# Renewing the scaling of one half beside its own iterations, taking the mixing logits from rows without their mean removed, and new orders at the begin, in layer 1's first steps and at the bridge

## The chip, the cores and the metric

The kernel runs on one core of a Trainium2 chip, as one launch. The core has five engines with queues of their own: TensorE (PE in the profile), VectorE (DVE), ScalarE (ACT), GpSimd (POOL) and SyncE (SP), which here only starts transfers. They meet in semaphores. Weights and activations are in HBM, tiles in SBUF (128 partitions), and the results of matrix products in PSUM, of which this kernel uses eight banks of 128 by 512 fp32: six called `ring`, two called `scores`. The metric is the device time of one launch in microseconds (us).

## The reference

Sixteen sequences of 64 tokens, 512 wide, run through two layers. In short:

```python
x = x + xattn0(layernorm(x), ctx)          # 32 heads of 128, 8 key/value groups, biases, no mask
x = x + ffn0(layernorm(x))                 # base product + 8 gated experts of rank 16
x = x + xattn1(layernorm(x), ctx, ctx)     # same heads, rotary tables taken by position, key mask
x = x + ffn1(layernorm(x))                 # below

def ffn1(x):                               # x is [tokens, 4 streams of 128]
    x_norm = x * rsqrt(mean(x * x) + RMS_EPS)
    H_res  = sinkhorn_log(x_norm @ W_res.T + H_res_base)       # 4 x 4 for each token
    H_pre  = softmax(x_norm @ W_pre.T + H_pre_base)
    H_post = softmax(x_norm @ W_post.T + H_post_base)
    H_res  = (1 - g) * I + g * H_res
    y      = einsum('tnc,tn->tc', x_streams, H_pre) @ W_branch
    return einsum('tij,tjc->tic', H_res, x_streams) + einsum('tc,tn->tnc', y, H_post)

def sinkhorn_log(logits):                  # Z = logits / 0.1, 50 times:
    u = -logsumexp(Z + v[..., None, :], -1)
    v = -logsumexp(Z + u[..., :, None], -2)
    return exp(Z + u[..., :, None] + v[..., None, :])
```

## The kernel before

The 1024 tokens are 8 tiles of 128, in two halves of four tiles. Each fp32 product is made of three products of rounded parts (`split_product`, L507 to L509): high by high, low by high, high by low. ScalarE makes a high part by a copy, and GpSimd (weights, L1265 and L1274) or VectorE (activations) subtracts it from the original to get the low part.

Attention goes in 16 steps for each layer. A step is one key/value group with its four query heads for one half. In a step TensorE makes the scores (L596), the values, the queries and keys of the next step, the output product of the step before (`project_out`), and at the end the product of probabilities with values, called pv here (L687). VectorE and ScalarE do the softmax meanwhile, with the multiplication by the inverse sums on GpSimd (L1307). In layer 0 a step is h of group g; in layer 1 steps 0 to 8 mostly do half 0 (step 1 does group 0 of half 1), and steps 9 to 15 do half 1.

In layer 1 a query head or the key is turned by the rotary tables in four operations: ScalarE copies the two halves of the partitions crosswise (`swap_halves`, L966 and L967), GpSimd multiplies this by the sine (L1289), VectorE multiplies the product itself by the cosine (L1523, `turn_qk`), and GpSimd adds the two (L1292, `turn_add`). GpSimd does two operations for each of the five products, and then the low parts of the weights.

Step 9 is the bridge (`bridge_halves`). There half 0 has its last output sums, and the kernel begins its last network for that half: mean and variance of each row of x, the row without its mean (`centre`, L1495), its transpose on TensorE (`turn_centred`, L821), a copy by ScalarE (L931), the product with the 24 mixing columns (`mix_logits`, L830), and the logits (`make_logits`, L1555). The 50 scaling iterations of half 0 run on VectorE between the operations of steps 10 to 15.

Half 1 gets its last sums behind step 15. Its 50 iterations then run on VectorE with nothing beside them but the mixing of half 0 on ScalarE and TensorE. An iteration is six levels of two small instructions (multiply the kernel matrix by the other side's factors, L2025; sum, L2027; reciprocal, L2028; then the same for the other side). The iterations are in a linear form, and twice, after 16 and after 32 of them, the kernel matrix is renewed: ScalarE takes logarithms of the factors (L1215), VectorE adds them to the log form (L2042 to L2044), ScalarE takes the exponential (L1199), and VectorE sets a factor to one (L2045). Only then does the next iteration start. The result sets `h_ready`, after which the last four tiles are mixed on ScalarE, TensorE, GpSimd and VectorE and written out.

The orders are written out by hand. Every engine works strictly in the order of its code.

## Time and profile before

| | us |
|---|---|
| median of 3 runs | 1213.37 (1211.72 to 1213.95) |
| profiled execution, its own time | 1215.57 |
| its span | 1213.8 |
| TensorE busy | 1141.2 (94%) |
| VectorE busy | 771.6 (64%) |
| GpSimd busy | 598.6 (49%) |
| ScalarE busy | 540.2 (45%) |
| chain that ended last: TensorE, GpSimd, VectorE, ScalarE | 71%, 11%, 8%, 3% of the span |

A row of the timeline gives the start, the duration in us, the engine, the line of the code, the operation, and output and inputs by name; xN says how many instructions are merged, and the bracket how long the engine was idle before and what ended that. A clock of 1.00 is TensorE's full 2.4 GHz.

### The profile page before, as it was taken

To read this page: it belongs to the slowest core of one execution; us is meant where nothing else is said; L and a number is where in the kernel's file an instruction comes from. 1 tells how busy PE (TensorE), PEld (TensorE's weight loads), DVE (VectorE), ACT (ScalarE), POOL (GpSimd) and SP (SyncE) were. 2 spreads that over 40 slices of the span, in tenths; PEclk is the share of its full clock that TensorE was granted. 3 is DMA by queue.
4 is the path that set the end of the run, shared out by engine and by line. 5 is a ranking of instruction groups with operands and counts; after the bars stand their busy time and mean duration, and the time that the engine had idled before them with its cause. 6 is when DMAs were issued, how large, how long until landed. Compare 5 with 4: busy or idle time off the path is not lost.

```text
span 1213.8 us, 20093 instructions
## 1 busy us (share of the span) xinstructions
PE 1141.2 (94%) x7060; PEld 897.2 (74%) x7060; DVE 771.6 (64%) x2079; ACT 540.2 (45%) x916; POOL 598.6 (49%) x378
## 2 busy tenths in 40 slices
PE   6999999999999999999989999999999999998762
PEld 4788888888888888777768888888877888876520
...
PEclk9999999999999999999989999999999999998886
...
DMA packets 59115, 70.94 MB, mean 58 GB/s; under 512 B 7088, under 2 KB 31280, under 8 KB 59056
## 3 DMA queue, kind: packets, MB, share of 16 engines
...
q10 hardware_dynamic: 576, 0.02, 0.0%
...
## 4 chain that ended last, share of the span: by engine, by line
PE 71%; POOL 11%; DVE 8%; issue 6%; ACT 3%; DMA 1%; POOLq 0%; SPq 0%; DVEq 0%
PE ring L507 20%; PE ring L509 20%; PE ring L508 20%; PE scores L596 4%; POOL rot L1289 4%; PE ring L687 3%; POOL wq_lo L1265 2%; POOL wo_lo L1265 2%; POOL q L1292 2%; DVE red L2027 1%; DVE fac L2028 1%; DVE sink_t L2025 1%; PE ring L612 1%; PE ring L891 1%; DMA wv_raw<-in_wkv 1%
## 5 line engine op out<-in xcount | busy, mean ns | idle before, releaser
L507 PE MATMUL ring<-z_hi,wq_hi 128*128 128x512 f32 x512 | 201.3, 393 | 1.9 <-DVE z_lo L1512 1.9
L507 PE MATMUL ring<-wo_hi,o_hi 128*128 128x512 f32 x496 | 197.4, 398 | 4.5 <-POOL wo_lo L1265 2.5
L509 PE MATMUL ring<-z_hi,wq_lo 128*128 128x512 f32 x512 | 200.4, 391 | 0.0
L508 PE MATMUL ring<-z_lo,wq_hi 128*128 128x512 f32 x512 | 200.3, 391 | 0.0
L509 PE MATMUL ring<-wo_hi,o_lo 128*128 128x512 f32 x496 | 194.1, 391 | 0.0
L508 PE MATMUL ring<-wo_lo,o_hi 128*128 128x512 f32 x496 | 193.7, 390 | 0.0
L1530 DVE TENSOR_TENSOR x<-ring,x 128x512 f32<-128x512 f32 x120 | 82.4, 688 | 134.9 <-PE ring L509 133.1
L1307 POOL TENSOR_TENSOR probs<-probs,row_inv_sb 128x512 f32<-128x512 f32 x64 | 66.0, 1053 | 198.6 <-DVE row_inv_sb L1705 198.6
L1265 POOL TENSOR_TENSOR wq_lo<-wq_raw,wq_hi 128x2048 fp32r<-128x2048 f32 x23 | 106.0, 4610 | 75.7 <-ACT wq_hi L949 75.7
L1265 POOL TENSOR_TENSOR wo_lo<-wo_raw,wo_hi 128x2048 fp32r<-128x2048 f32 x22 | 101.6, 4618 | 77.2 <-ACT wo_hi L949 77.2
L1073 ACT ACTIVATE o_hi<-ring 128x512 fp32r<-128x512 f32 x128 | 65.8, 599 | 140.4 <-PE ring L687 138.5
L507 PEld LDWEIGHTS ring<-z_hi,wq_hi 128*128 128x128 f32 x512 | 97.0, 189 | 22.9 <-DVE z_lo L1512 2.1
L508 PEld LDWEIGHTS ring<-z_lo,wq_hi 128*128 128x128 f32 x512 | 96.8, 189 | 20.3 <-issue 0.2
L509 PEld LDWEIGHTS ring<-z_hi,wq_lo 128*128 128x128 f32 x512 | 96.7, 189 | 20.2
L507 PEld LDWEIGHTS ring<-wo_hi,o_hi 128*128 128x128 f32 x496 | 93.4, 188 | 24.3 <-issue 3.7
L1729 DVE TENSOR_TENSOR o_lo<-ring,o_hi 128x512 fp32r<-128x512 f32 x128 | 81.2, 683 | 45.8 <-ACT o_hi L1073 45.8
L509 PEld LDWEIGHTS ring<-wo_hi,o_lo 128*128 128x128 f32 x496 | 93.5, 188 | 20.3
L508 PEld LDWEIGHTS ring<-wo_lo,o_hi 128*128 128x128 f32 x496 | 93.7, 189 | 18.7
L1289 POOL TENSOR_TENSOR rot<-rot,sin 128x512 f32<-128x512 f32 x80 | 104.1, 1301 | 6.7 <-ACT rot L967 6.7
L1523 DVE TENSOR_TENSOR rot<-ring,cos 128x512 f32<-128x512 f32 x80 | 55.2, 691 | 76.2 <-ACT rot L967 76.2
L1723 DVE TENSOR_TENSOR probs_t_lo<-scores,probs_t_hi 128x512 fp32r<-128x512 f32 x64 | 41.5, 683 | 96.7 <-ACT probs_t_hi L1030 96.7
L1013 ACT ACTIVATE probs<-probs 128x512 f32<-128x512 f32 x64 | 39.6, 632 | 114.4 <-DVE probs L1688 114.2
...
## 6 DMA issues: line engine op xcount, KB each, us to landing
...
```

The lines of the kernel that those rows point to most:

```text
L507: pe.matmul(dst, hi_a[c], hi_b[c], start=(c == 0), stop=False)
L508: pe.matmul(dst, hi_a[c], lo_b[c], start=False, stop=False)
L509: last = pe.matmul(dst, lo_a[c], hi_b[c], start=False, stop=stop and c == n - 1)
L596: mm = pe.matmul(scores[quad(i), f, kh * GH * S:(kh + 1) * GH * S], k[:, at:at + BLK], q_by_seq[:, seq].rearrange("p h s -> p (h s)"), sta ...
L1073: act.activation(o_view(o_hi, i), pv_bank(r, i), ACT.Copy).then_inc(a["o_hi_ready"], 1)
L1265: pool.tensor_tensor(lo[:], raw[:], hi[:], ALU.subtract).then_inc(done, 1)
L1289: pool.tensor_tensor(rot[:, 2 + b, :], rot[:, 2 + b, :], sin[:, half(h)], ALU.mult).then_inc(a["qk_sin"], 1)
L1307: pool.tensor_tensor(by_row(probs[:, f]), by_row(probs[:, f]), over_keys(row_inv_sb[:, f, :]), ALU.mult)\
L1523: dve.tensor_tensor(rot[:, b, :], src, cos[:, half(h)], ALU.mult).then_inc(a["qk_read"], 1)
L1530: dve.tensor_tensor(x[:, tile, :], bank(banks, 7 + i), x[:, tile, :], ALU.add).then_inc(a["o_added"], 1)
L1723: dve.tensor_tensor(probs_t_lo[:, f].rearrange("p a n -> p (a n)"), scores[:, f, :], probs_t_hi[:, f].rearrange("p a n -> p (a n)"), ALU.s ...
L1729: dve.tensor_tensor(o_view(o_lo, i), pv_bank(r, i), o_view(o_hi, i), ALU.subtract).then_inc(a["o_split"], 1)
```

## The change

Six edits are made.

- **Begin.** The four tiles of x are loaded first. VectorE normalises half 0 before it splits the context, and ScalarE and VectorE take context and z in turn. TensorE's `first_projections` transposes z before the key and value products, and puts one part of the value product behind the first query head. The normalised half 1 is kept in `wo_raw`. GpSimd gathers the rotary tables before the bias additions. The transposes of the tables are spread over steps 0 and 1, and ScalarE, not VectorE, copies the sines out.
- **Layer 1's first steps.** The rotations of the first products are placed between the normalisations. In step 0 products 1 and 4 get their sine on VectorE (`DVE_SINES`): it reads the two halves of the partitions crosswise itself, and GpSimd subtracts. Step 1 makes its value product, in a bank of its own, ahead of the scores. Step 1's query weights are split in four parts.
- **Un-centred logits.** `turn_centred` transposes x itself. With the column sums of the mixing weights (`mix_sums`, four small products in step 2), the mean is taken out afterwards: `scaled_mean` makes mean times the root, `logits_base` makes sums times that minus the base, and `make_logits` subtracts it. `centre` remains for half 1 only, for the mixing, and nothing on TensorE waits for it in the logits.
- **Bridge.** The split of the output weights moves behind the rotations, on ScalarE and GpSimd. TensorE's pv waits for nine `qk_read` in place of ten.
- **Step 14.** GpSimd splits the output weights ahead of the query weights.
- **Renewal in half 1.** After iterations 16 and 32 the factors go to a spare place, and two more iterations run with the old kernel matrix while four small operations of VectorE (`renew`) and two of ScalarE make the new one in another tile. The factor of one side is then corrected by a product, and the iterations go on with the new one. There are still 50 iterations.

GpSimd at the bridge, before (`wv_lo`, `wo_lo`, `wq_lo`, `wk_lo` are low parts of weights; `probs` is the softmax; `rot`, `q`, `k` are the rotation):

```order
L1265 TENSOR_TENSOR wv_lo<-wv_raw,wv_hi 128x512
L1307 TENSOR_TENSOR probs<-probs,row_inv_sb 128x512 x2
L1265 TENSOR_TENSOR wo_lo<-wo_raw,wo_hi 128x2048
L1289 TENSOR_TENSOR rot<-rot,sin 128x512
L1292 TENSOR_TENSOR q<-rot 128x8x64
```

and after the last rotation of that step:

```order
L1289 TENSOR_TENSOR rot<-rot,sin 128x512
L1292 TENSOR_TENSOR k<-rot 128x512
L1265 TENSOR_TENSOR wq_lo<-wq_raw,wq_hi 128x2048
L1265 TENSOR_TENSOR wk_lo<-wk_raw,wk_hi 128x512
L1265 TENSOR_TENSOR wv_lo<-wv_raw,wv_hi 128x512
```

The same engine now, at the end of the bridge:

```order
L1376 TENSOR_TENSOR rot<-rot,sin 128x512
L1379 TENSOR_TENSOR k<-rot 128x512
L1350 TENSOR_TENSOR wq_lo<-wq_raw,wq_hi 128x2048
L1350 TENSOR_TENSOR wk_lo<-wk_raw,wk_hi 128x512
L1350 TENSOR_TENSOR wo_lo<-wo_raw,wo_hi 128x2048
L1350 TENSOR_TENSOR wv_lo<-wv_raw,wv_hi 128x512
```

The 128x2048 subtraction for `wo_lo` stood between the softmax product and the rotations, and stands now behind the low parts of the query and key weights.

GpSimd in step 0 of layer 1, before:

```order
L1307 TENSOR_TENSOR probs<-probs,row_inv_sb 128x512 x2
L1289 TENSOR_TENSOR rot<-rot,sin 128x512
L1292 TENSOR_TENSOR k<-rot 128x512
L1289 TENSOR_TENSOR rot<-rot,sin 128x512
L1292 TENSOR_TENSOR q<-rot 128x8x64
L1289 TENSOR_TENSOR rot<-rot,sin 128x512
L1292 TENSOR_TENSOR q<-rot 128x8x64
L1289 TENSOR_TENSOR rot<-rot,sin 128x512
L1292 TENSOR_TENSOR q<-rot 128x8x64
L1289 TENSOR_TENSOR rot<-rot,sin 128x512
L1292 TENSOR_TENSOR q<-rot 128x8x64
L1265 TENSOR_TENSOR wq_lo<-wq_raw,wq_hi 128x2048
```

and now:

```order
L1394 TENSOR_TENSOR probs<-probs,row_inv_sb 128x512 x2
L1376 TENSOR_TENSOR rot<-rot,sin 128x512
L1379 TENSOR_TENSOR k<-rot 128x512
L1379 TENSOR_TENSOR q<-rot 128x8x64
L1376 TENSOR_TENSOR rot<-rot,sin 128x512
L1379 TENSOR_TENSOR q<-rot 128x8x64
L1376 TENSOR_TENSOR rot<-rot,sin 128x512
L1379 TENSOR_TENSOR q<-rot 128x8x64 x2
L1359 TENSOR_TENSOR wq_lo<-wq_raw,wq_hi 128x4x128 x4
L1350 TENSOR_TENSOR wk_lo<-wk_raw,wk_hi 128x512
L1350 TENSOR_TENSOR wo_lo<-wo_raw,wo_hi 128x2048
```

Two of the five multiplications by the sine are gone, and the query weights come in four pieces.

VectorE at the first renewal of half 1, before:

```order
L2028 RECIPROCAL fac<-red 128x8 x2
L2031 REGISTER_ALU
L2031 COMPARE_AND_BRANCH
L2042 TENSOR_TENSOR lse<-lse,fac 128x2x8 x2
L2043 TENSOR_TENSOR sink_t<-sink_z,lse 128x32 x2
L2044 TENSOR_TENSOR sink_t<-sink_t,lse 128x32 x2
L2045 MEMSET fac 128x8 x2
L2031 UNCONDITIONAL_BRANCH
L2031 ISA
L2025 TENSOR_TENSOR sink_t<-sink_k,fac 128x32 x2
```

and now:

```order
L2157 TENSOR_REDUCE red<-sink_t 128x8 x2
L2176 TENSOR_TENSOR lse<-lse,red 128x2x16
L2159 RECIPROCAL fac<-red 128x8 x2
L2180 TENSOR_TENSOR sink_t<-sink_z,lse 128x64
L2154 TENSOR_TENSOR sink_t<-sink_k,fac 128x32 x2
L2183 TENSOR_TENSOR sink_t<-sink_t,lse 128x64
L2157 TENSOR_REDUCE red<-sink_t 128x8 x2
L2159 RECIPROCAL fac<-red 128x8 x2
L2154 TENSOR_TENSOR sink_t<-sink_k,fac 128x32 x2
L2157 TENSOR_REDUCE red<-sink_t 128x8 x2
L2159 RECIPROCAL fac<-red 128x8 x2
L2204 TENSOR_TENSOR fac<-fac,lse 128x8 x2
```

The rows at L2176, L2180 and L2183 (and a reciprocal at L2173 before these rows) now stand between levels of the iterations, and L2204 is the one level that is added.

```diff
-REFRESHES, ROUNDS, ROUND, LAST_ROUND = 2, 2, 8, 2
+REFRESHES, ROUND, SWITCH, LAST_ROUND = 2, 16, 2, 16
 START_LEVELS = 1
-ROUNDS_LEVELS = 6 * ROUNDS * ROUND
-SEGMENT_LEVELS = ROUNDS_LEVELS + 3
 RING = 6
+DVE_SINES = (1, 4)
...
+        def value_bank(layer, s, banks):
+
+            return ring[:, 3, :] if layer and isinstance(s, int) and s == 1 else bank(banks, 0)
...
+        def swaps_done(idx, n):
+
+            if isinstance(idx, int) and idx < 10:
+                return idx + n + 1 - (sum(place < n for place in DVE_SINES) if idx else 0)
+            return idx + (n + 1 - len(DVE_SINES))
...
         def levels_done(c):
 
-            return c * (2 * SEGMENT_LEVELS) + 2 * (START_LEVELS + ROUNDS_LEVELS)
+            return START_LEVELS + 6 * ROUND * (c + 1) + c
...
+        def kernel_of(c, h):
+
+            return Z[:, spare(h)] if c == 1 else K[:, quarter(h)]
...
+            for t in range(HT):
+                sp.dma_start(x[:, t, :], x_of[:, t, :]).then_inc(x_in[t], 16)
             load_w(*qkv_loads(0)[1], 0, None)
             for c in range(KC):
                 sp.dma_start(rot[:, c, :], ctx_of[:, c, half(0)]).then_inc(ctx_in[c], 16)
             load_w(*qkv_loads(0)[2], 0, None)
-            for t in range(HT):
-                sp.dma_start(x[:, t, :], x_of[:, t, :]).then_inc(x_in[t], 16)
             load_w(*qkv_loads(0)[0], 0, None)
...
+                values_first = layer_of(a) and isinstance(s, int) and s == 1
+                if layer_of(a) and isinstance(s, int) and s == 2:
+                    pe.wait_ge(mix_in, 16)
+                    pe.wait_ge(consts_made, 3)
+                    for c in range(KC):
+                        mm = pe.matmul(sums_bank, ones, mix_w[:, c, :], start=(c == 0), stop=(c == KC - 1))
+                    mm.then_inc(consts_made, 1)
+                if values_first:
+                    pe.wait_ge(a["qk_read"], s * 5 + 4)
+                elif not first:
                     make_scores()
 
                 if st.fresh:
...
+                    turn_tables(0, 0)
+                elif not last:
+                    pe.wait_ge(a["qk_read"], s * 5 + (8 if first else 9 if bridge else 10))
+                sines_too = not layer_of(a) and isinstance(s, int) and s == 1
+                if sines_too:
+                    pe.wait_ge(a["o_added"], 3)
+                    turn_tables(1, 0)
...
+                norm_turn(0, (0, 1))
+                hi_hi(key_bank, wk_hi, wk_hi_done)
+                norm_turn(0, (2, 3))
+                hi_hi(values_bank, wv_hi, wv_hi_done)
+                hi_lo(key_bank, wk_hi)
+                lo_hi(key_bank, wk_lo, wk_lo_done, a["qk_ready"])
+                hi_lo(values_bank, wv_hi)
                 pe.wait_ge(z_split, HT)
...
+                    if i == 0:
+                        lo_hi(values_bank, wv_lo, wv_lo_done, a["vt_ready"])
...
-                pe.wait_ge(zc_ready, n + 1)
+                pe.wait_ge(att[1]["o_added"], (4 * BRIDGE - HT if n < HT else 8 * GROUPS - 2 * HT) + n + 1)
+                if n == 0:
+                    pe.wait_ge(consts_made, 5)
                 for c in range(KC):
...
+                if first and layer_of(a):
+                    outputs_hi()
                 if not last:
                     if st.fresh_after and not last_group:
                         act.wait_ge(a["qk_ready"], s * 5 + 10)
-                        split_hi(wq_raw, wq_hi, wq_in, st.n_next + 2, wq_hi_done)
+                        if first and layer_of(a):
+                            split_wq_hi_parts(st.n_next + 2)
+                        else:
...
-                    act.wait_ge(a["op_ready"], s * 4)
-                    split_hi(wo_raw, wo_hi, wo_in, st.o + 2, wo_hi_done)
...
+                    norm_root(0)
                     split_hi(wk_raw, wk_hi, wk_in, 1, wk_hi_done)
                     for c in range(KC):
                         act.wait_ge(ctx_in[c], 16)
                         act.activation(ctx_hi[:, c, half(0)], rot[:, c, :], ACT.Copy).then_inc(ctx_hi_done, 1)
+                        norm_hi(0, ((0,), (1,), (), (2, 3))[c])
...
+                act.wait_ge(sink_order, 2 * levels_done(c))
+                act.activation(red[:, :, first_half], fac[:, :, first_half], ACT.Ln).then_inc(sink_from_act, 1)
+                act.wait_ge(sink_to_act, 3 + c)
+                act.activation(Z[:, first_half] if c == 0 else K[:, HT:], T[:, first_half], ACT.Exp).then_inc(sink_from_act, 1)
...
+                    minus = n in sines
+                    if not minus:
+                        pool.wait_ge(a["qk_swapped"], swaps_done(idx, n))
+                        pool.tensor_tensor(rot[:, 2 + b, :], rot[:, 2 + b, :], sin[:, half(h)], ALU.mult).then_inc(a["qk_sin"], 1)
+                        pool.wait_ge(a["qk_sin"], swaps_done(idx, n))
                     pool.wait_ge(a["qk_read"], idx + n + 1)
                     pool.tensor_tensor(q_by_seq[:, :, i, :] if i < GH else by_seq(k[:]),
-                                       by_seq(rot[:, b, :]), by_seq(rot[:, 2 + b, :]), ALU.add)\
...
+                last_weights = layer_of(a) and isinstance(s, int) and s == 14
+                if last_weights:
                     split_lo(wo_raw, wo_hi, wo_lo, wo_hi_done, st.o + 1, wo_lo_done)
-                if layer_of(a) and not last:
...
+                    if st.fresh and not last_weights:
                         split_lo(wo_raw, wo_hi, wo_lo, wo_hi_done, st.o + 1, wo_lo_done)
...
+            def scaled_mean(n, count):
+
+                t = STREAM_TILES[n]
+                dve.wait_ge(root_order, roots_before(n) + 1)
+                dve.tensor_tensor(mean_var[:, t:t + count, 1], mean_var[:, t:t + count, 0], root[:, t:t + count, 1], ALU.mult)\
+                    .then_inc(root_order, 1)
+
+            def logits_base(n):
+
+                t = STREAM_TILES[n]
+                dve.wait_ge(root_order, roots_before(n) + 2)
+                dve.scalar_tensor_tensor(out=logits[:, t, :], in0=mix_sums[:], scalar=mean_var[:, t, 1:2], in1=mix_base_sb[:],
+                                         op0=ALU.mult, op1=ALU.subtract).then_inc(root_order, 1)
 
...
+                    if n in sines:
+                        dve.tensor_tensor(rot[0:64, 2 + b, :], src[64:128, :], sin[64:128, half(h)], ALU.mult)
+                        dve.tensor_tensor(rot[64:128, 2 + b, :], src[0:64, :], sin[0:64, half(h)], ALU.mult)
...
-                    for n in range(3):
-                        centre(n)
                     turn_some((0,))
                     invert_root(0, HT)
-                    turn_some((1, 2))
-                    centre(3)
+                    turn_some((1,))
+                    scaled_mean(0, HT)
+                    turn_some((2,))
+                    for n in range(HT):
+                        logits_base(n)
                     turn_some((3,))
...
+            def renew(c, part):
+
+                z, t = Z[:, second_half], T[:, first_half]
+                if part == 0:
+                    dve.wait_ge(sink_order, 2 * levels_done(c))
+                    dve.reciprocal(lse[:, 1, first_half], fac[:, 1, first_half]).then_inc(start_order, 1)
+                elif part == 1:
+                    dve.wait_ge(sink_from_act, 5 + 2 * c)
+                    dve.tensor_tensor(lse[:, :, second_half], lse[:, :, second_half], red[:, :, first_half], ALU.add)\
+                        .then_inc(start_order, 1)
+                elif part == 2:
+                    dve.wait_ge(start_order, 8 + 3 * c + 2)
+                    dve.tensor_tensor(t, z, over_cols(lse[:, 0, second_half]), ALU.add).then_inc(start_order, 1)
+                elif part == 3:
+                    dve.wait_ge(start_order, 8 + 3 * c + 3)
+                    dve.tensor_tensor(t, t, over_rows(lse[:, 1, second_half]), ALU.add).then_inc(sink_to_act, 1)
+
+            def beside_first(c):
...
+            iterations(done + 6, 2, 7, 0)
+            done += 6 * (ROUND - 1)
             for c in range(REFRESHES):
-                done += ROUNDS_LEVELS
-                level(sink_from_act, c * 2 + 3, sink_order, lambda t: dve.tensor_tensor(lse[:, :, t], lse[:, :, t], fac[:, :, t], ALU.add))
-                level(sink_order, done + 1, sink_order, lambda t: dve.tensor_tensor(T[:, t], Z[:, t], over_cols(lse[:, 0, t]), ALU.add))
-                level(sink_order, done + 2, sink_to_act, lambda t: dve.tensor_tensor(T[:, t], T[:, t], over_rows(lse[:, 1, t]), ALU.add))
-                level(sink_from_act, c * 2 + 4, sink_order, lambda t: dve.memset(fac[:, 1, t], 1.0))
-                done += 3
-                iterations(done, ROUNDS, ROUND)
-            done += ROUNDS_LEVELS
-            for i in range(LAST_ROUND):
-                iteration(done)
-                done += 6
+                iteration(done, c, gives=spare)
+                iteration(done + 6, c, took=spare, beside=beside_first(c))
+                iteration(done + 12, c, beside=beside_second(c))
+                done += 6 * (SWITCH + 1)
+                level(sink_order, done, sink_order, lambda t: dve.tensor_tensor(
+                    fac[:, 1, t], fac[:, 1, t], lse[:, 1, t.start - HT:t.stop - HT], ALU.mult))
+                done += 1
+                dve.wait_ge(sink_from_act, 6 + 2 * c)
+                if c == 0:
+                    iteration(done, 1)
+                    iterations(done + 6, 2, 6, 1)
+                    done += 6 * (ROUND - SWITCH - 1)
```

## Rows read from the trace of the kernel before

**Rows 1.** The page: busy time, and TensorE's clock in 40 slices.
```profile
PE 1141.2 (94%) x7060; PEld 897.2 (74%) x7060; DVE 771.6 (64%) x2079; ACT 540.2 (45%) x916; POOL 598.6 (49%) x378
...
PEclk9999999999999999999989999999999999998886
```

**Rows 2.** Timeline of the begin, TensorE and GpSimd.
```profile
22.33 0.50 PE L507 MATMUL ring<-z_hi,wq_hi 128*128 128x512 f32 x1 [1.90 <-DVE z_lo L1512]
...
54.03 1.97 PE L574 MATMUL ring<-ident,rot 128*128 128x128 f32 x16 [0.78 <-ACT q L955]
57.27 0.51 PE L687 MATMUL ring<-probs_t_hi,v_hi 32*128 32x256 f32 x8 [1.28 <-issue]
...
16.87 5.01 POOL L1274 TENSOR_TENSOR wq_lo<-wq_raw,wq_hi 128x512 fp32r<-128x512 f32 x4 [4.19 <-ACT wq_hi L944]
```

**Rows 3.** Timeline of layer 1's first steps, TensorE, GpSimd and VectorE.
```profile
622.24 3.64 PE L596 MATMUL scores<-q,k 128*32 128x256 f32 x32 [5.40 <-POOL q L1292]
...
627.90 4.62 POOL L1265 TENSOR_TENSOR wo_lo<-wo_raw,wo_hi 128x2048 fp32r<-128x2048 f32 x1
...
629.14 5.62 DVE L1688 TENSOR_TENSOR probs<-probs,row_max_sb 128x512 f32<-128x512 f32 x2
```

**Rows 4.** The chain that ended last: scores of steps 2 and 4.
```profile
656.27 1.86 PE scores L596 x32
...
719.18 1.86 PE scores L596 x32
```

**Rows 5.** Timeline of the bridge, VectorE, GpSimd and TensorE.
```profile
894.78 5.00 DVE L1485 SCALAR_TENSOR_TENSOR root<-root_mul,mean_var,root_add 128x2 f32<-128x2 f32 x4
...
894.80 4.58 POOL L1265 TENSOR_TENSOR wo_lo<-wo_raw,wo_hi 128x2048 fp32r<-128x2048 f32 x1 [6.40 <-ACT wo_hi L949]
917.80 1.29 POOL L1292 TENSOR_TENSOR k<-rot 128x512 f32<-128x512 f32 x1
...
900.24 0.70 PE L821 MATMUL ring<-ident,cos 128*128 128x128 f32 x4 [2.03 <-DVE cos L1495]
...
910.50 0.96 PE L830 MATMUL ring<-mix_w,bo_row 128*128 128x24 f32 x8
...
917.15 0.51 PE L687 MATMUL ring<-probs_t_hi,v_hi 32*128 32x256 f32 x8 [1.21 <-DVE rot L1523]
```

**Rows 6.** Windows: length, busy of the five engines, TensorE's granted clock, DMA.
```profile
20.00:40.00 20.00, 18.00 (x105) 14.12 (x104) 15.62 (x28) 9.07 (x16) 8.92 (x8) 0.91 0.57 166
622.00:628.00 6.00, 5.76 (x38) 3.15 (x39) 4.56 (x10) 2.53 (x3) 6.00 (x4) 0.53 0.03 6
900.00:905.00 5.00, 4.76 (x18) 4.04 (x19) 2.47 (x6) 4.81 (x8) 2.26 (x2) 0.66 0.01 3
917.00:922.00 5.00, 4.85 (x80) 3.31 (x80) 1.88 (x7) 4.71 (x8) 4.59 (x3) 0.66 0.01 3
```

**Rows 7.** Timeline of step 15, TensorE, VectorE and GpSimd.
```profile
1084.32 0.47 PE L507 MATMUL ring<-wo_hi,o_hi 128*128 128x512 f32 x1 [1.86 <-POOL wo_lo L1265]
...
1094.80 0.51 PE L687 MATMUL ring<-probs_t_hi,v_hi 32*128 32x256 f32 x8
...
1085.21 1.28 DVE L1688 TENSOR_TENSOR probs<-probs,row_max_sb 128x512 f32<-128x512 f32 x2
...
1079.58 4.60 POOL L1265 TENSOR_TENSOR wo_lo<-wo_raw,wo_hi 128x2048 fp32r<-128x2048 f32 x1
```

**Rows 8.** Timeline of half 1's iterations, VectorE and ScalarE.
```profile
1147.58 0.28 DVE L2042 TENSOR_TENSOR lse<-lse,fac 128x16 f32<-128x16 f32 x2 [3.69 <-ACT fac L1215]
...
1149.57 0.29 DVE L2025 TENSOR_TENSOR sink_t<-sink_k,fac 128x32 f32<-128x32 f32 x2
...
1172.61 0.32 DVE L2028 RECIPROCAL fac<-red 128x8 f32<-128x8 f32 x2
...
1175.09 0.29 DVE L2025 TENSOR_TENSOR sink_t<-sink_k,fac 128x32 f32<-128x32 f32 x2
...
1173.20 1.28 ACT L1199 ACT_TABLE_LOAD   x1
```

314 lines of the change are left out of this document (178 added, 136 removed).

## The prediction

> **What bounds the kernel now.** I read the page first: TensorE is busy for 1141.2 of 1213.8 us, and its clock is at full level in nearly all slices [rows 1]. So time is to be had only where TensorE waits, where its clock falls after a wait, and at the end, where the work is a serial chain on VectorE. The waits and the timeline of each engine show four such places. At the begin TensorE waits 1.90 us for the first low parts of z and later 0.78 and 1.28 us around the turned rotary tables [rows 2]. In layer 1's step 1 the scores wait 5.40 us for the last rotated query [rows 3]. At the bridge there are 2.03 us before the transposes and 1.21 us before pv [rows 5]. In half 1's iterations VectorE itself stands still at the two renewals [rows 8]. Between these places TensorE runs without a gap: the scores of steps 2 and 4 are 62.91 us apart, 31.45 us a step [rows 4], and an earlier start there is an earlier end.
>
> After each wait the clock is lower. It is 0.91 over 20 us at the begin, 0.53 over 6 us at step 1, 0.66 over 5 us twice at the bridge [rows 6]. Time lost is length times what is missing: 1.8, 2.8, 1.7 and 1.7 us.
>
> **The begin.** The first query product starts at 22.33 us behind z_lo [rows 2]. Its weights are not the limit: their low parts start at 16.87, four in 5.01 us, 1.25 us each, so the first is there at 18.1. With x loaded first, z can be ready by then, but TensorE's list ahead of that product now ends with the context's low products. I let it start at 18.7, 3.6 us earlier. Four products of the values (0.9 us) come behind it instead of before it, so 2.7 us are left. Of the 1.8 us that the clock cost I count half, 0.9, since TensorE still waits on loads. In step 0 the waits of 0.78 and 1.28 us go (2.1 us), because pv no longer waits for the cosines and the tables are turned in parts; the transposes themselves stay. What is late next is the rows of the tables: eight gathers behind the last weight part (near 23 us) are issued in some 10 us, well ahead of 48 us, where they are used. ScalarE's four sine copies lie beside products in step 1. Sum 5.7; bounds 2.7 and 7.0.
>
> **Layer 1's first steps.** The first two rotations now stand before most of the normalisation on VectorE, so GpSimd's first addition is some 1.4 us earlier; ScalarE then puts two high parts ahead of swap 3, which gives 0.4 us back: 1.0 us for the scores of step 0. In step 0 GpSimd loses two multiplications, which take what its additions take, 1.29 us [rows 5]: 2.6 us, at the price of four half-width products on VectorE (2 x 1.3 us), which has gaps there. That brings step 1's scores from 622.24 to 618.7 (3.5). The value product, 12 matmuls at 0.23 us, fills the wait instead of following it (2.7). With TensorE busy, the clock should not fall (2.8). Sum 9.0. Late next is GpSimd: behind the rotations it has 5.0 + 1.3 + 4.6 us of weight parts and then the values' 1.3. VectorE's subtraction of the row maximum took 5.62 us for two instructions while GpSimd's 4.62 us `wo_lo` ran, and 1.28 us where it did not [rows 3, 7]; I expect one of the two to be held again until about 630. Then GpSimd multiplies the probabilities until 634.5, rotates 13.1 us, and ends at 647.6, just when TensorE wants step 2's scores. I take off 0.4. The four products for the column sums cost TensorE what a `mix_logits` costs, 0.9 us, as near 0.96 as the row at 910.50 shows [rows 5]. Net 7.7; bounds 4 and 9.
>
> **The bridge.** VectorE's four tiny operations on the root took 5.00 us [rows 5], with GpSimd's `wo_lo` beginning at the same moment for 4.58 us; with that moved, they should take 0.5. So ScalarE's root, and the swaps behind it, come 4.5 us earlier, and TensorE transposes x without waiting for `centre`. Laid out again with the same durations: five products of 2.73 us, four transposes of 0.44, four `mix_logits` of 0.87 and the values' transpose of 0.37 from 892.6 give 911.9; pv ends at 913.5. GpSimd's last addition would end at 914.7 (before: 917.80 + 1.29 = 919.1). The scores wait for it, so this new wait of 1.2 us takes the place of the 1.21 before pv. Gain at the scores: 4.4. Behind them the clock lost 1.7 us before; I count 1.0 back. The moved weights now put 1.9 us of ScalarE before `o_hi`; the first low part of o is then ready at 919.0, and TensorE needs it at 919.4: covered, but barely. If this cover goes, it costs at most those 1.9 us. Net 5.4; bounds 2 and 6.6. GpSimd has the same 27 us of work in each of the next steps against 31.45 [rows 4].
>
> A row and a rule on this: the shorter one of the two holds above was 4.5 us for a 0.1 us operation [rows 5]. The Trainium skill (SBUF — State Buffer, on the shared port pair) says that a VectorE operation with two SBUF inputs and a GpSimd operation exclude each other for a whole instruction. The trace agrees. The rule speaks against the new `scaled_mean` and `logits_base`, which have two SBUF inputs, beside GpSimd's rotations.
>
> **Step 15.** TensorE waits 1.86 us for `wo_lo` at 1084.32, which began only at 1079.58, behind `wq_lo` and `wk_lo` [rows 7]. It can begin 1.9 us earlier now, when ScalarE has made the high part behind the last output product, so that wait goes. But pv at 1094.80 depends on the softmax too, and now `wq_lo` runs at 1082.3 to 1086.9, exactly where the subtractions of step 15 stand (1085.21 before [rows 7]). Held as in rows 3, they make pv start at 1095.2, not held at 1092.5. I take 0 (bounds -1 and +2.3). Behind it VectorE is full, and gets eight more small operations of 0.12 us in place of nothing: 0.6 us more. The un-centred transposes gain nothing here, as tile 7's transpose stands behind three `mix_logits` in TensorE's order. Net -0.6; bounds -2 and +2.
>
> **Half 1's iterations.** The first renewal: VectorE was done 3.69 us before 1147.58, at 1143.89, and iterated again at 1149.57: 5.7 us. The second: 1172.93 to 1175.09: 2.2 us [rows 8]. Together 7.9 us. From 1149.57 to 1172.93 are 16 iterations of 1.46 us, so a level is 0.24 us and an operation 0.12. The number of iterations stays. Each renewal now costs four operations and one level: 0.75 us, 1.5 for both. It is covered if ScalarE has logarithm and exponential within the two iterations and the level that follow, 3.2 us: logarithm 0.3, VectorE's sums by 1.9, exponential at 2.3, its table load of 1.28 us [rows 8] before that. For the first renewal ScalarE does it ahead of the second half of the y terms, which then end at 1150.5; TensorE gets to them at 1150.7. Net 6.4; bounds 4 and 7.
>
> **Sum.** 5.7 + 7.7 + 5.4 - 0.6 + 6.4 = 24.6 us. The profiled execution took 1215.57 (1.8 more than its span), so 1191.0 on its scale; it was 2.2 us over the median of 1213.37, and I give the figure on the median's scale: 1188.8.
>
> **Rivals.**
> - Clock: the waits move rather than go, and the clock falls all the same (it fell after waits of 1.2 us too). Of the 4.7 us that I counted back nothing comes, and two more us go at new waits: 1213.4 - 17.9 = 1195.5. For it speaks that a 1.2 us wait stays at the bridge; against it, that step 1 has none left.
> - GpSimd holds VectorE: each of the five new two-input operations waits for a rotation of 1.30 us (6.5 us, half of it in idle time of VectorE), and step 15 ends 1 us later. Bridge 2.2, step 15 -1.6, layer 1's first steps 5: -17.7, so 1195.7. For it: 5.00 and 5.62 us in the rows. Against: GpSimd idles twice in that stretch.
> - Only the end gains: TensorE's earlier starts all run into GpSimd's list in steps 2 to 15, and only the begin and the iterations count: 12.1 - 0.6, so 1201.9. Against: GpSimd's 27 us against 31.45.
> - Slower: in half 1's steps every moved `wo_lo` holds a softmax subtraction for its full 4.6 us and the low part of the values 1.3 behind it, so that GpSimd's list, 27 + 3.2 us of waiting for the sums, becomes 36 and exceeds TensorE's step of 31.45 by 4.7. Five steps from 11 to 15 cost 23.5, and the clock falls in each (1.0 us): 1213.4 - 24.6 + 28.5 = 1217.3. It decides from 4.9 us a step. Against it: already before, half 1 has these subtractions in each step, without a wait of TensorE.
>
> **Numbers.** Forecast 0.58, clock 0.14, GpSimd holds VectorE 0.16, only the end 0.07, slower 0.03, and 0.02 that losses and gains cancel. 0.2% (2.4 us) is about what a measurement of this kernel can tell. Faster 0.94, within 0.02, slower 0.04. The range reaches from most of the upper bounds (-29.5) to both middle rivals with 2 us more: 1184 to 1198.
>
> **What would show it.** Right: no wait over 1 us in step 1 of layer 1, scores of step 2 some 13 us earlier than 656.27 (begin included); the four operations on the root in 0.5 us; bridge without a wait before the transposes; VectorE without an idle stretch over 0.5 us in half 1's iterations; the span near 1189. Wrong: subtractions of the row maximum of 5 us in most of steps 10 to 15 with TensorE waiting behind them, VectorE waiting for ScalarE's exponential, or a clock below 0.7 in step 1.

## The result and the profile after

The changed kernel took 1200.35 us (median, 1198.93 to 1201.35) against 1213.66 us: a ratio of 0.9888, 95% interval 0.9865 to 0.9911. The forecast was 1188.8, its range 1184 to 1198. So the kernel is faster, but by 13.3 us where 24.6 were forecast. The profiled execution took 1199.44 us (span 1197.6), 16.1 less than the profiled one of before.

The page of after, where it answers to [rows 1]: TensorE's busy time fell by 8.4 us, the span by 16.2.

```profile
span 1197.6 us, 19653 instructions
PE 1132.8 (95%) x7068; PEld 893.3 (75%) x7068; DVE 779.2 (65%) x2086; ACT 540.0 (45%) x914; POOL 598.5 (50%) x379
PEclk9999999999999999999999999999999999999787
```

Between the places of the change TensorE runs without a gap in both kernels, but for the passage from layer 0 to layer 1, where both have the same wait of 1.99 us. So the traces can be compared from mark to mark: the starts of TensorE's scores, of step 15's pv, and of the first iteration of half 1. Each column is one trace in us; "again" is a second trace of the changed kernel.

| from mark to mark | before | after | again | forecast gain | gain |
|---|---|---|---|---|---|
| start to scores of step 0, layer 0 | 37.02 | 35.83 | 37.59 | | 1.19 |
| to scores of step 2 | 53.56 | 52.42 | 52.45 | begin 5.7 | 1.14 |
| to scores of step 0, layer 1 | 508.48 | 508.39 | 508.46 | | 0.09 |
| to scores of step 2 | 57.15 | 52.25 | 52.24 | first steps 7.7 | 4.90 |
| to scores of step 9 | 220.17 | 220.14 | 220.13 | | 0.03 |
| to scores of step 11 | 75.35 | 71.89 | 71.84 | bridge 5.4 | 3.46 |
| to scores of step 15 | 125.82 | 125.81 | 125.78 | | 0.01 |
| to pv of step 15 | 17.25 | 18.71 | 18.70 | | -1.46 |
| to the first iteration | 25.16 | 24.92 | 24.91 | step 15 -0.6 | 0.24 |
| to the end | 93.84 | 87.24 | 87.20 | iterations 6.4 | 6.60 |
| sum | 1213.80 | 1197.60 | 1199.30 | 24.6 | 16.20 |

Steps 2 to 9 and 11 to 15 take the same time to 0.03 us, so no early start was lost between the places. What is missing is missing at them. The timeline of after, with its columns start, duration, engine, line, output and inputs, and in brackets the idle time before and who ended it:

```profile
16.34 1.30 ACT L996 ACTIVATE z_hi<-ring 128x512 fp32r<-128x512 f32 x2 [1.74 <-PE ring L544]
17.54 0.62 ACT L1009 ACTIVATE wv_hi<-wv_raw 128x512 fp32r<-128x512 f32 x1
...
18.22 1.19 PE L777 MATMUL ring<-ctx_hi,wv_hi 128*128 128x512 f32 x4 [1.20 <-ACT wv_hi L1009]
21.99 0.39 PE L525 MATMUL ring<-z_hi,wq_hi 128*128 128x512 f32 x1
60.44 0.47 PE L525 MATMUL ring<-z_hi,wq_hi 128*128 128x512 f32 x1 [0.89 <-POOL wq_lo L1350]
...
617.80 1.50 PE L615 MATMUL scores<-q,k 128*32 128x256 f32 x24 [0.43 <-POOL q L1379]
623.04 6.51 DVE L1799 TENSOR_TENSOR probs<-probs,row_max_sb 128x512 f32<-128x512 f32 x2
637.88 0.50 PE L525 MATMUL ring<-wo_hi,o_hi 128*128 128x512 f32 x1 [0.81 <-DVE rot L1631]
...
887.43 0.61 DVE L1575 SCALAR_TENSOR_TENSOR root<-root_mul,mean_var,root_add 128x2 f32<-128x2 f32 x4
907.94 0.85 PE L615 MATMUL scores<-q,k 128*32 128x256 f32 x12 [1.56 <-POOL k L1379]
914.05 4.63 POOL L1350 TENSOR_TENSOR wo_lo<-wo_raw,wo_hi 128x2048 fp32r<-128x2048 f32 x1
939.29 0.47 PE L721 MATMUL ring<-probs_t_hi,v_hi 32*128 32x256 f32 x5 [1.03 <-DVE x L1638]
...
1067.20 4.61 POOL L1350 TENSOR_TENSOR wo_lo<-wo_raw,wo_hi 128x2048 fp32r<-128x2048 f32 x1 [4.28 <-ACT wo_hi L1009]
1074.42 4.20 DVE L1799 TENSOR_TENSOR probs<-probs,row_max_sb 128x512 f32<-128x512 f32 x2
1085.44 0.51 PE L721 MATMUL ring<-probs_t_hi,v_hi 32*128 32x256 f32 x8 [2.21 <-DVE v_lo L1823]
...
1134.12 1.28 ACT L1302 ACT_TABLE_LOAD   x1
1135.83 0.26 ACT L1302 ACTIVATE sink_z<-sink_t 128x64 f32<-128x64 f32 x1 [0.43 <-DVE sink_t L2183]
1136.88 0.28 DVE L2204 TENSOR_TENSOR fac<-fac,lse 128x8 f32<-128x8 f32 x2
```

The waits of [rows 2] at the begin are gone, but a new one of 1.20 us stands earlier and one of 0.89 us later. The wait of 5.40 us in [rows 3] has become 0.43 and 0.81. The root of [rows 5] takes 0.61 us in place of 5.00, TensorE no longer waits before the transposes, and 1.56 and 1.03 us of waiting are new. At the start of step 15 GpSimd has stood idle for 4.28 us, and two subtractions take 4.20 us in place of the 1.28 of [rows 7]. The renewal of [rows 8] stops VectorE no longer: ScalarE waits for VectorE, not the other way round.

### The profile page after: what moved, and what is told of

Same layout as the page of the kernel before. It is cut to its first block, busy times and chain, and to the rows that moved or that the text cites. A ratio compares the mean times of both kernels' runs of the same rounds, so it can differ in the third digit from the quotient of the medians.

```text
span 1197.6 us, 19653 instructions
## 1 busy us (share of the span) xinstructions
PE 1132.8 (95%) x7068; PEld 893.3 (75%) x7068; DVE 779.2 (65%) x2086; ACT 540.0 (45%) x914; POOL 598.5 (50%) x379
## 3 DMA queue, kind: packets, MB, share of 16 engines
q0 software_dynamic: 384, 1.05, 0.5%
## 4 chain that ended last, share of the span: by engine, by line
PE 78%; DVE 12%; POOL 4%; ACT 2%; issue 2%; DMA 1%; POOLq 0%; SPq 0%; DVEq 0%; ACTq 0%
PE ring L525 23%; PE ring L527 22%; PE ring L526 22%; PE scores L615 4%; PE ring L721 3%; DVE red L2157 2%; DVE fac L2159 2%; DVE sink_t L2154 2%; POOL rot L1376 1%; DVE probs L1799 1%; POOL q L1379 1%; PE ring L640 1%; POOL wo_lo L1350 1%; DVE o_lo L1840 1%; ACT wo_hi L1009 1%
## 5 line engine op out<-in xcount | busy, mean ns | idle before, releaser
L1350 POOL TENSOR_TENSOR wq_lo<-wq_raw,wq_hi 128x2048 fp32r<-128x2048 f32 x22 | 101.5, 4612 | 78.9 <-ACT wq_hi L1009 78.9
L1376 POOL TENSOR_TENSOR rot<-rot,sin 128x512 f32<-128x512 f32 x78 | 101.3, 1299 | 14.6 <-ACT rot L1027 14.6
```

Source lines behind the costliest of these rows:

```text
L1350: pool.tensor_tensor(lo[:], raw[:], hi[:], ALU.subtract).then_inc(done, 1)
L1376: pool.tensor_tensor(rot[:, 2 + b, :], rot[:, 2 + b, :], sin[:, half(h)], ALU.mult).then_inc(a["qk_sin"], 1)
```

## The experiments

Diffs are against the changed kernel (after) unless it is said otherwise. The runs of one kernel lie 0.8 to 4.6 us apart, so a term of 1 us can only be read from the marks of a trace, and the marks of the prologue themselves vary by more than that.

### Half 1's iterations alone, in the kernel before

The constants, `iteration`, `renew` and ScalarE's `refresh` of the change, put into the kernel before; nothing else.

> The kernel before with one part of the change: half 1's scaling renews its kernel beside the iterations. Theory (this term of the forecast was sized right, and the losses lie elsewhere): first iteration to the end of the span falls from 93.8 us to about 87.3 (6.6 less, the difference between the traces of the kernels before and after), all earlier starts stay where they were, so about 1207 against 1213.7, ratio 0.9945. Rival (the end gained only because the earlier parts shifted its other work): less than 3 us, a ratio above 0.9975, with VectorE standing still behind ScalarE's exponential.

Measured: 1207.11 us (1206.24 to 1208.87), ratio 0.9946, interval 0.9929 to 0.9963. First iteration to end: 87.05 us, against 93.84. The theory holds. This last stretch lies between 87.0 and 88.2 us in all traces with the new iterations, and at 92.6 and 93.8 in the two with the old ones. The 6.6 us of one pair are thus good to about 1 us; the medians give 6.55.

### The prologue

Old prologue: loads in the order `wk`, context, `wv`, x, and the lists of all engines up to the first query product as before.

> The kernel after with the prologue as before: x loaded behind the context, and each engine's list up to the first query product in the old order; the tables' rows and their turning in parts stay as in the kernel after. Theory: the new prologue only moved TensorE's idle time from behind the context's products to ahead of them, so the scores of step 0 come within 1 us of where they are in the kernel after (35.2 to 37.5 us in four traces; with the old prologue 37.02 and 34.55 in two), and the step 0 to step 2 stretch stays 52.4. Rival (the forecast's reading, 3.6 minus 0.9 plus 0.9 us for the clock): the scores of step 0 at 38 us or later, and a median 2.5 us or more above that of the kernel after.

Measured: 1198.91 us (1197.73 to 1199.56), scores of step 0 at 36.97 us, step 0 to step 2 52.42. So the new prologue gains nothing that the times show (the median is even 1.4 us lower than that of after). By traces, the old prologue has the scores of step 0 at 34.55, 36.97, 37.02 and 37.82 us, the new one (eleven traces) at 35.2 to 37.6, 36.1 in the middle: about 0.9 us less, inside spreads of 3.3 and 2.4. The theory holds. The rival, which is the forecast's reading, falls.

Then the new prologue with the wait at 18.22 taken away: `wv_hi` on ScalarE ahead of z's last two tiles, and the context's last low part on VectorE ahead of theirs.

```diff
-                        norm_hi(0, ((0,), (1,), (), (2, 3))[c])
+                        norm_hi(0, ((0,), (1,), (), ())[c])
                     split_hi(wv_raw, wv_hi, wv_in, 1, wv_hi_done)
+                    norm_hi(0, (2, 3))
...
-                        norm_lo(0, (c,))
+                        norm_lo(0, ((0,), (1,), (), (2, 3))[c])
```

> The kernel after with ScalarE making wv's high part before the high parts of z's last two tiles, and VectorE the last low part of the context before the low parts of those tiles. Theory (TensorE's idle time ahead of 18.2 us is what counts, not where the first query product stands): the wait of 1.2 us for wv_hi goes, and the scores of step 0 come about 1.2 us earlier than in the kernel after, whose four traces so far have them at 35.2 to 37.5 us, 35.6 the middle; so 34.0 to 34.8. Rival (the loads or a serial chain behind z set it): scores of step 0 at 35.2 or later, with a new wait of 0.5 to 1.2 us for z_lo or for a low part of the context in its place.

Measured: 1197.42 us (1197.10 to 1197.87), scores of step 0 at 34.00. The timeline of TensorE in this run, to be read against 18.22 above:

```profile
15.30 1.39 PE L544 MATMUL ring<-ident,q 128*128 128x128 f32 x8
16.45 1.17 PE L777 MATMUL ring<-ctx_hi,wv_hi 128*128 128x512 f32 x4
```

The wait is gone and no other came. The three traces with this edit (the two runs of repairs below are the others) have the scores of step 0 at 33.9, 34.0 and 35.1 us, below all eleven traces without it; the old prologue once came at 34.55. So what counts is TensorE's idle time ahead of this point, not where the first query product stands.

### Step 0 of layer 0

`cosines_out(0)` on ScalarE moved from ahead of `wq_hi` to behind `wk_hi`.

> The kernel after with ScalarE making wq's and wk's high parts in step 0 of layer 0 ahead of the first half of the cosines. Theory: the wait of 0.89 us for wq_lo at 60.44 us comes from these 0.9 us of the cosines' copy, which stand ahead of wq_hi, and GpSimd's 4.63 us behind it; from the scores of step 0 to those of step 2 it is 51.5 to 51.7 us in place of 52.42. Rival (the value product of step 1 then waits for the cosines' bank, or ScalarE starts no earlier since it waits for TensorE's last query product): 52.2 or more.

Measured: step 0 to step 2 51.50 us; no wait at that place. The theory holds for the stretch. The median, 1200.43 us (1197.91 to 1202.51), does not show the 0.9 us: in the trace 1.5 us were lost to the clock in step 15 (below).

### Layer 1's first steps

`DVE_SINES = ()`, and ScalarE swaps all five products again:

> The kernel after with the two sine products of step 0 in layer 1 back on GpSimd. Theory (the forecast's term of 2.6 us is right, and GpSimd sets this place in both kernels): from the scores of step 0 to those of step 1 it is 23.0 to 23.8 us in place of 21.16, with a wait of 2.3 to 3.0 us for GpSimd's last addition, which the value product no longer hides; if the clock falls behind that wait, 0.5 to 2.7 us more up to the scores of step 2. Rival (the value product in the wait makes the two products on VectorE unneeded): under 22.2 us.

Measured: 1201.80 us (1200.76 to 1204.19). Scores of step 0 to step 1: 23.22 us, with a wait of 2.48 us for GpSimd; step 1 to step 2 1.26 us longer. The theory holds.

The scores of step 1 ahead of the value product again:

```diff
-                if values_first:
-                    pe.wait_ge(a["qk_read"], s * 5 + 4)
-                elif not first:
+                if not first:
                     make_scores()
...
-                if first or values_first:
+                if first:
                     make_scores()
```

> The kernel after with the scores of step 1 in layer 1 ahead of the value product again, on TensorE alone. Theory (the term of 2.7 us is right in kind, but the value product takes 3.4 us where it stands now, with 0.43 us of waiting behind it): TensorE waits 3.0 to 3.6 us for GpSimd's last rotated query, and from the scores of step 0 to those of step 2 it is 54.7 to 55.3 us in place of 52.25, and 1 to 2.7 us more if the clock falls behind that wait. Rival (GpSimd's list, not TensorE's, sets the scores of step 2, so the value product would be hidden either way): under 53.2 us.

Measured: scores of step 0 to step 2 54.96 us, 2.71 more than after, with a wait of 3.29 us and the clock at its lower level behind it.

```profile
619.55 3.38 PE L615 MATMUL scores<-q,k 128*32 128x256 f32 x32 [3.29 <-POOL q L1377]
```

The kind of the term is confirmed, and its size only as a sum. The value product takes 2.88 us behind the scores, and the scores 1.44 us more at the lower clock; of these 4.3 us some 1.5 come back, because TensorE, being late, no longer has the waits of after behind them (0.81 us at 637.88 among them). That is why the 1 to 2.7 us expected for the clock did not come on top. The median, 1205.31 us (1204.11 to 1206.60), is higher by 2.3 us more than this explains; its trace has 1.5 us of that as clock in step 15 and 0.8 us as a longer last stretch.

`wo_lo` behind the subtractions, and `wv_lo` behind the rotations of step 1 (`values_late`):

```diff
+                        if first and layer_of(a):
+                            pool.wait_ge(a["shifted"], s * 2 + 4)
                         split_lo(wo_raw, wo_hi, wo_lo, wo_hi_done, st.o + 1, wo_lo_done)
```

> The kernel after with GpSimd's wo_lo in layer 1 waiting until VectorE has subtracted the row maximum of step 1, and wv_lo behind step 1's rotations. Theory (the 0.81 us before the outputs of step 1 come from the subtraction, held for 5 us by wo_lo and wv_lo, and the multiplications and rotations behind it): the two subtractions of step 1 take about 3 us or less in place of 6.51, GpSimd's multiplications start 0.5 to 1 us earlier, and from the scores of step 1 to those of step 2 it is 30.3 to 30.7 us in place of 31.09. Rival (GpSimd's list is full there, so a pause only moves its work): 31.0 or more.

Measured: 1199.83 us (1199.02 to 1199.98); step 1 to step 2 29.79 us, 1.30 less, more than expected.

```profile
623.40 2.13 DVE L1804 TENSOR_TENSOR probs<-probs,row_max_sb 128x512 f32<-128x512 f32 x2
625.61 4.63 POOL L1350 TENSOR_TENSOR wo_lo<-wo_raw,wo_hi 128x2048 fp32r<-128x2048 f32 x1 [1.23 <-DVE probs L1804]
630.18 2.07 POOL L1395 TENSOR_TENSOR probs<-probs,row_inv_sb 128x512 f32<-128x512 f32 x2
```

GpSimd gives away 1.23 us here and yet multiplies the probabilities 1.3 us earlier (12.0 us behind the scores of step 1, against 13.3), since the subtractions take 2.13 us in place of 6.51. The wait at 637.88 is gone. The run moved `wv_lo` too, so the gain belongs to both moves together.

### The bridge

The weights' parts moved alone, in the kernel before (centred rows stay):

```diff
-                if bridge:
-                    split_lo(wo_raw, wo_hi, wo_lo, wo_hi_done, st.o + 1, wo_lo_done)
...
-                    if st.fresh and not bridge:
+                    if st.fresh:
                         split_lo(wo_raw, wo_hi, wo_lo, wo_hi_done, st.o + 1, wo_lo_done)
```

> The kernel before with one thing of the change: at the bridge wo's high and low part come behind the rotations (ScalarE ahead of the attention's output, GpSimd behind wk_lo). The transposes still take centred rows. Theory (the move of the weights is what gained at the bridge, and un-centring gained nothing of its own): the root's four operations take about 0.6 us in place of 5.00, and from the scores of step 9 to those of step 11 it is 71.5 to 72.8 us in place of 75.35, as in the kernel after (71.89). Rival (un-centring is needed, since the centred rows are ready too late for TensorE even with the root early): 73.5 or more, with 1.5 us or more of waiting before the transposes.

Measured: 1208.87 us (1206.78 to 1209.92), ratio 0.9949. Scores of step 9 to step 11: 71.85 us, to 0.04 us what the whole change reaches. No wait before the transposes, the root in 0.62 us:

```profile
895.88 0.62 DVE L1481 SCALAR_TENSOR_TENSOR root<-root_mul,mean_var,root_add 128x2 f32<-128x2 f32 x4
```

The reverse, un-centred rows with the weights in their old place:

> The kernel after with wo's high and low parts at the bridge where they were before: ahead of the root on ScalarE and ahead of the rotations on GpSimd; the transposes still take un-centred rows. Theory: the four operations on the root are held again, for about 4.5 us, but TensorE's transposes no longer depend on them; GpSimd's rotations start later by most of 4.6 us, so k at the bridge comes later and the scores of step 10 wait; behind the bridge GpSimd has 4.6 us less, the subtractions of step 10 are not held by wo_lo, and the 1.03 us before pv of step 10 go. From the scores of step 9 to those of step 11: the kernel after has 71.89, the kernel before 75.35; here 74 or more, if the move of the weights is what gained, and under 72.5, if un-centring alone gains it. From step 10 to 11: 31.5 to 31.9 in place of 32.98.

Measured: 1207.17 us (1205.59 to 1207.63); step 9 to 11 76.75 us, 1.4 more than before the change; step 10 to 11 31.80.

```profile
887.93 5.01 DVE L1580 SCALAR_TENSOR_TENSOR root<-root_mul,mean_var,root_add 128x2 f32<-128x2 f32 x4
887.93 4.59 POOL L1352 TENSOR_TENSOR wo_lo<-wo_raw,wo_hi 128x2048 fp32r<-128x2048 f32 x1 [6.39 <-ACT wo_hi L1009]
897.63 0.55 PE L878 MATMUL ring<-ident,x 128*128 128x128 f32 x3 [2.68 <-ACT cos L991]
```

The wait moved one station on: TensorE now waits for ScalarE's copy, which stands behind the root. So all of the bridge's gain up to step 11 came from the place of `wo_lo`, none from the un-centred rows. The rest of the change at the bridge (un-centred rows, nine `qk_read` in place of ten) did bring step 10's scores 0.8 us earlier, 38.91 us behind those of step 9 against 39.68; step 10 gave it back, with 32.98 us against 32.17. Whether it would be kept where step 10 has no wait, no run tells, as the third place of `wo_lo` below was tried with un-centred rows only.

The attention's output ahead of `wo_hi` on ScalarE:

```diff
-                early_wo = not first and (last_group or layer_of(a))
+                early_wo = not first and not bridge and (last_group or layer_of(a))
```

> The kernel after with one line back: at the bridge ScalarE makes the high part of the attention's output ahead of wo's high part, as before. Theory: the 1.9 us of wo_hi delayed VectorE's low parts and the softmax of step 10, so GpSimd stood 2.33 us waiting for the row sums and TensorE 1.03 us before step 10's pv. With the order back the row sums come 1.5 to 1.9 us earlier, the wait of 1.03 us goes, and from the scores of step 10 to those of step 11 it is 31.8 us in place of 32.98: 1.1 us in all. Rival (GpSimd's list sets it, since wo_lo now stands behind the rotations): the 1.03 us stays to within 0.3, since GpSimd ends its weight parts at 920.4 whatever ScalarE does. In either case about 1199, within the noise of the times; the trace decides.

Measured: 1200.10 us (1198.26 to 1201.98); step 10 to 11 32.97 us, the wait before pv 1.05. The theory fell, the rival holds:

```profile
912.55 4.61 POOL L1350 TENSOR_TENSOR wo_lo<-wo_raw,wo_hi 128x2048 fp32r<-128x2048 f32 x1
...
914.53 3.18 DVE L1799 TENSOR_TENSOR probs<-probs,row_max_sb 128x512 f32<-128x512 f32 x1
...
918.01 1.40 DVE L1799 TENSOR_TENSOR probs<-probs,row_max_sb 128x512 f32<-128x512 f32 x1
```

VectorE reaches the subtraction earlier and then stands in it for 3.18 us, until 0.55 us behind the end of GpSimd's `wo_lo` (917.16). The second subtraction lies over `wv_lo` in the same way (1.40 us). So I gave `wo_lo` a third place, behind the root and ahead of the rotations (ScalarE makes `wo_hi` ahead of the root, while it is idle):

```diff
+                if early_low:
+                    pool.wait_ge(root_var, HT)
+                    split_lo(wo_raw, wo_hi, wo_lo, wo_hi_done, st.o + 1, wo_lo_done)
```

> The kernel after with wo's parts at the bridge between the root's operations and the rotations: ScalarE makes the high part while it waits for the root's input, GpSimd waits until VectorE has the four root operations and then makes the low part, ahead of the rotations. Theory (what costs is the overlap of a long GpSimd operation with a VectorE operation that reads two tiles, at the bridge the root's, in step 10 the subtractions): the root stays at 0.6 us, from the scores of step 9 to those of step 10 it stays 38.9 us (0.5 more at most, since GpSimd's rotations wait for ScalarE's swaps later on), and from step 10 to 11 it is 31.8 us as in the run with the weights ahead of the rotations, in place of 32.98: 1.2 us gained. Rival (GpSimd's first rotation, now about 1.8 us later, sets k at the bridge): 38.9 becomes 40.5 or more and the sum of both stretches gains nothing.

Measured: 1199.96 us (1198.39 to 1202.56); step 9 to 10 38.89 us, step 10 to 11 31.82, 1.16 less. The theory holds for the stretches; the median does not resolve 1.2 us.

```profile
887.87 0.61 DVE L1581 SCALAR_TENSOR_TENSOR root<-root_mul,mean_var,root_add 128x2 f32<-128x2 f32 x4
888.57 4.60 POOL L1352 TENSOR_TENSOR wo_lo<-wo_raw,wo_hi 128x2048 fp32r<-128x2048 f32 x1 [7.08 <-DVE root L1581]
916.46 0.68 DVE L1805 TENSOR_TENSOR probs<-probs,row_max_sb 128x512 f32<-128x512 f32 x1
917.44 0.68 DVE L1805 TENSOR_TENSOR probs<-probs,row_max_sb 128x512 f32<-128x512 f32 x1
```

### Step 15

GpSimd's order in step 14: `last_weights = False` (old order), and then `wo_lo` between `wq_lo` and `wk_lo`.

> The kernel after with GpSimd's order in step 14 as before: wq_lo, wk_lo, then wo_lo. Theory: in the kernel after, wo_lo first makes GpSimd stand 4.28 us for ScalarE's wo_hi and pushes wq_lo onto the softmax subtractions of step 15 (4.20 us for two in place of 1.28). With the old order the wait of 1.8 us before step 15's output product comes back, the subtractions take 1.3 us again, and from the scores of step 15 to its pv it is 17.3 us in place of 18.71: 1.4 us less. Rival (the forecast's bound): the new order costs nothing or gains up to 2 us, and undoing it makes that stretch longer.

> The kernel after with GpSimd's order in step 14 wq_lo, wo_lo, wk_lo. Theory (GpSimd's idle 4.28 us is the cause): wq_lo fills the time in which GpSimd waited for wo_hi, wo_lo is then ready at about 1072.1 where TensorE wants it at 1071.7, and all is over before the subtractions at 1074.4, which take 1.3 us for two. pv of step 15 then starts 15.8 to 16.5 us after the scores in place of 18.71: 2.2 to 2.9 us less. Rival (TensorE or VectorE sets this stretch anyway): under 1.5 us less, no more than the old order gives.

Measured: 1197.06 us (1196.59 to 1198.44) and 1197.41 us (1195.26 to 1199.25). Scores to pv 15.78 and 15.79 us, both 2.9 less than after. The old order gave twice the 1.4 us expected. The middle one gave the 2.9 that its theory had, but no more than the old order, as its rival said: TensorE waits 1.78 us for `wo_lo` in the one and 0.55 in the other, and pv starts at the same point. So the chain of VectorE's softmax and `v_lo` sets pv, and the wait that the change set out to take away lay beside it. The rows, first the old order's, then the middle one's:

```profile
1072.90 0.47 PE L525 MATMUL ring<-wo_hi,o_hi 128*128 128x512 f32 x1 [1.78 <-POOL wo_lo L1350]
...
1069.17 4.61 POOL L1350 TENSOR_TENSOR wo_lo<-wo_raw,wo_hi 128x2048 fp32r<-128x2048 f32 x1
1076.13 1.30 DVE L1799 TENSOR_TENSOR probs<-probs,row_max_sb 128x512 f32<-128x512 f32 x2
1084.24 0.51 PE L721 MATMUL ring<-probs_t_hi,v_hi 32*128 32x256 f32 x8 [1.38 <-DVE v_lo L1823]
```

### The repairs together, and the changed kernel again

> The kernel after with four repairs: wv's high part and the context's last low part earlier in the prologue; wq's high part ahead of the cosines in step 0; wo's parts at the bridge between the root and the rotations; GpSimd's order wq_lo, wo_lo, wk_lo in step 14. Theory (the four places are independent, since TensorE runs without a gap between them): 1.8 + 0.9 + 1.2 + 2.9 = 6.8 us less than the kernel after, 1193.5, ratio to the kernel before 0.983. Rival (an earlier start runs into the next limit, as in three places of this change): 1196 or more.

Measured: 1193.94 us (1192.66 to 1194.31), ratio 0.983, interval 0.9817 to 0.9844. The expected 1193.5 was met to 0.4 us: the terms add up.

> The four repairs of the run before with the one on wo_lo in layer 1 as the fifth. Theory: 0.4 to 0.8 us less than the run with four, 1193.2 to 1193.6, within the noise of the times, and the same stretches in the trace. Rival (the fifth repair costs elsewhere): 1194.5 or more.

Measured: 1192.57 us (1190.60 to 1193.53), ratio 0.9818, interval 0.9805 to 0.9832: below both kernels. It is 1.4 us under the run with four where 0.4 to 0.8 were expected, but their ranges overlap, and the two traces are 0.1 us apart: the fifth repair gains its 1.35 us in step 1 there, and the prologue takes 1.15 back.

> The kernel after, unchanged. The traces account for 16.2 us of difference where the first comparison gave 13.3. Theory (chance in the prologue and in the clock behind the wait of 1.99 us near 518 us, plus a high execution of the kernel before under the profile): a median of 1198.9 to 1200.4, 14 to 15.5 us below the kernel before. Rival (the gain is 13.3 and the two profiled executions mislead): a median of 1200.5 or more, with less than 13.8 us of difference.

Measured: 1200.23 us (1199.27 to 1201.38) against 1213.95: 13.7 us. Neither text is met in full: the median is in the theory's range, but the difference is under it and just within the rival's (under 13.8). The 16.2 us of the two traces are too much by some 2.5 us. The execution of before under the profile was 1.6 us over the median of its nine runs, and "again" has 1.8 us more in the prologue than the first trace of after.

## Why the prediction was wrong

The forecast named the right places and the right sign, but the sum was 8.4 us too large by the traces and 11 by the medians. Step by step:

- **The begin, 5.7 forecast, 2.3 measured.** Here the sum failed most. The step that failed is the start of the first query product. "I let it start at 18.7": the first query product started at 21.99, 0.34 us earlier and not 3.6. Two errors are in it. With x loaded first, the context came later, so TensorE had its idle time ahead of the context's products (their first at 12.59 us, before at 5.89) instead of behind them; and from 18.22 on it had 16 products of the context (3.77 us) to run, which the forecast had as good as done. The start of one product is no measure of a gain where its order changes; the idle time ahead of the last gap is. Of the clock 1.76 us came back, not 0.9 (36 matmuls took 9.92 us and now 8.16), and the value products cost their 0.9: 0.34 + 1.76 - 0.91 = 1.19. This is one pair of traces: the second trace of the changed kernel has the scores 0.6 us later than before, and with the old prologue the median is no higher, so of this part of the term nothing is shown to be left. In step 0 the waits went as forecast (2.1 us), but GpSimd's `wq_lo` became late by 0.89 us, a wait that the forecast did not name.
- **Layer 1's first steps, 7.7 forecast, 5.0 measured.** The two products on VectorE gained what they should (undone: 2.06 us up to step 1's scores, 3.3 up to step 2's), the value product too (undone: 2.71). Three terms fell short. The value product with the wait behind it took 3.44 us and not 2.7. The held subtraction was forecast, and GpSimd's times behind it came nearly as laid out, but its price was 1.3 us and not 0.4, as the forecast looked only at the scores of step 2: it delayed GpSimd's multiplications, and by them the rotations, whose banks TensorE's outputs need in step 1 before the scores of step 2 are due. And the scores of step 0 did come 1.2 us earlier in the four traces of changed kernels in which the clock held near 518 us (507.3 us from step 2, against 508.5 before), but not in this one.
- **The bridge, 5.4 forecast, 3.5 measured.** Up to step 10's scores it went as laid out: 4.24 us gained against 4.4, the root in 0.61 us, a new wait of 1.56 for k against 1.2. "I count 1.0 back" for the clock: 0.8 came. New in step 10 are the wait of 1.03 us before pv, and 0.4 us ahead of its first query product (912.95), which stays when the wait is taken away. The wait is the step that failed: the forecast called it "covered, but barely". It had named `wo_hi` ahead of `o_hi` as its possible cause, "at most those 1.9 us"; the experiment shows that this costs nothing, and that `wo_lo` behind the rotations holds the subtraction of step 10.
- **Step 15, -0.6 forecast, -1.2 measured.** The forecast saw `wq_lo` come to lie over the subtractions, gave pv 0.4 us later than before if they were held and 2.3 earlier if not, and took 0 between the two. The order of events was as laid out: `wo_lo` began 0.5 us behind the scores, and `wq_lo` ran over the subtractions. They were held (4.20 us), and what the hold costs was right too (2.7 us forecast, 2.9 measured). What failed is both starts of pv, forecast about 1 us too early, and the 0 taken between them: pv came 1.46 us later. There was nothing to gain: the softmax sets pv at 15.8 us behind the scores in the old order too, also in the kernel before with `wo`'s parts moved at the bridge (15.76). The trace of before had 17.25 because 24 matmuls behind its wait took 7.18 us, at the lower clock, in place of the 5.57 of that kernel. So the new order cost 2.9 us, of which this loss of the clock in the trace of before hides 1.5.
- **Half 1's iterations, 6.4 forecast, 6.6 measured.** Right, in its mechanism too: VectorE has no idle stretch over 0.4 us in them, where it had 3.69 and twice 0.95.
- **The clock.** 4.7 us were counted back, and 5.2 came at their places (1.76, 2.67, 0.8). But the changed kernel lost 1.5 us over 24 matmuls (1.1 by the next mark) behind a wait that had cost none in the trace of before, below.

Of the rivals, "GpSimd holds VectorE" was the nearest: its mechanism is what took the gain in layer 1, in step 10 and in step 15. But it put the price on the new operations of the logits. These were held at the bridge (2.58 us for four, one alone takes 0.24; 0.84 for one that alone takes 0.15), and TensorE waited for none of them; the price lay on the subtractions. "Clock" said that nothing comes back, and nearly all of it came. "Only the end gains" named the nearest time, 1201.9, by luck: its mechanism did not occur, as the stretches between the places kept their length. No rival had the failure at the begin.

Of the signs, those for single places came (no wait over 1 us in step 1, the root in 0.61 us, no wait before the transposes, no standstill in the iterations); the scores of step 2 came 7.4 us earlier than 656.27 and not 13. Subtractions of 5 us in most of steps 10 to 15 did not come: they took 0.7 to 1.7 us up to step 14.

The Trainium skill (SBUF — State Buffer, on the shared port pair) says that a VectorE operation with two SBUF inputs and a GpSimd operation that reads SBUF lock each other out for a whole instruction. The runs agree for the subtraction and for the root: 3.18 and 5.01 us beside `wo_lo`, 0.68 and, for four, 0.61 us where GpSimd was idle or only waited. By this rule the sum should have been made with each long GpSimd operation laid over each such VectorE operation, at the new times.
